# Order of TensorE's work for the shared experts and the slot table in the last layer's slot stage

### What does this kernel compute?

```python
weights, indices = _gate(xf, gw, gb)               # 4 of 32 experts for each token
cw = jnp.zeros((T, E), xf.dtype).at[jnp.arange(T)[:, None], indices].add(weights)
def body(y, p):
    w1e, b1e, w3e, b3e, w2e, b2e, we = p
    h = jax.nn.silu(xf @ w1e + b1e) * (xf @ w3e + b3e)
    return (y + we[:, None] * (h @ w2e + b2e), None)
y, _ = jax.lax.scan(body, y0, (w1, b1, w3, b3, w2, b2, cw.T))
z = jax.nn.silu(xf @ sw1 + sb1) * (xf @ sw3 + sb3) @ sw2 + sb2
return (y + z).reshape(shape)
```

### What was edited?

On TensorE, `hidden(3)` and `outputs(2)` stand ahead of the loop over the blocks. In the round of unit `g`, TensorE issues `hidden(g + 1)` in place of `hidden(g)` ahead of the round's first block, and `outputs(g)` behind the first block's table products, where the old order had `outputs(g - 1)` ahead of them. The last round (`b = 15`) has neither. All other engines keep their programs.

```diff
                     outputs(pe, 0)
                     hidden(pe, 2)
                     outputs(pe, 1)
+                    hidden(pe, 3)
+                    outputs(pe, 2)
                     for b in range(B):
-                        if b % 3 == 0:
-                            g = 3 + b // 3
-                            if g < 8:
-                                hidden(pe, g)
-                            outputs(pe, g - 1)
+                        g = 3 + b // 3
+                        if b % 3 == 0 and g + 1 < 8:
+                            hidden(pe, g + 1)
                         run(b, b % 2, b == 0, b == B - 1)
+                        if b % 3 == 0 and g < 8:
+                            outputs(pe, g)
                     return
```

### Where does the old version spend its time?

How to read it: one execution, slowest core, us unless ns; L and a number is a source line. 1 busy time by engine, 2 the same in 40 slices (tenths; PEclk the granted TensorE clock), 3 DMA queues, 4 the chain that set the end, 5 groups by cost and what they waited for, 6 DMA issues and landing times. The chain is left out here.

```text
span 1594.8 us, 31497 instructions
## 1 busy us (share of the span) xinstructions
PE 1205.6 (76%) x8039; PEld 845.9 (53%) x8041; DVE 999.7 (63%) x2404; ACT 702.1 (44%) x1377; POOL 654.3 (41%) x832
## 2 busy tenths in 40 slices
PE   3997379998848859947789977599736668989720
PEld 1665356675535534425667756377533346767510
DVE  4996623325769953896468845588678545555444
ACT  3885033342348854757068831488511013333200
POOL 3773042214647710310057731377400045555476
PEclk9997589998979979968979976699857779999855
DMA  4331232213611110012111100434111124345443
GB/s 140 118 118 65 73 122 64 66 50 115 186 41 40 33 60 1 0 33 79 29 33 35 31 13 1 151 118 155 65 37 60 62 58 132 122 132 114 107 125 112
DMA packets 110101, 123.30 MB, mean 77 GB/s; under 512 B 19555, under 2 KB 95180, under 8 KB 108876
## 3 DMA queue, kind: packets, MB, share of 16 engines
q1 hardware_dynamic: 98892, 92.00, 18.2%
q0 software_dynamic: 11136, 30.42, 7.3%
HBM read 89.85 MB, written 32.51 MB: 77 GB/s over the span
## 5 line engine op out<-in xcount | busy, mean ns | idle before, releaser
L357 POOL TENSOR_TENSOR a_t<-a_t,a_mx 128x512 f32<-128x512 f32 x256 | 267.3, 1050 | 124.9 <-DVE a_mx L375 116.4
L369 DVE TENSOR_TENSOR a_t<-a_ps,a_bias 128x512 f32<-128x512 f32 x256 | 169.4, 683 | 45.0 <-PE a_ps L501 41.1
L1349 PE MATMUL f_re_ps<-f_w_in,f_re_xT 128*128 x544 | 188.7, 471 | 0.0
L517 PE MATMUL a_ps<-ident,a_p 128*128 128x128 f32 x1024 | 170.2, 290 | 22.6 <-ACT a_p L453 12.4
L445 ACT ACTIVATE a_pT<-a_ps 128x512 f32<-128x512 f32 x256 | 152.7, 596 | 49.1 <-PE a_ps L517 47.7
L453 ACT ACTIVATE a_p<-a_t 128x512 f32<-128x512 f32 x256 | 160.3, 628 | 27.1 <-POOL a_t L357 26.5
L375 DVE TENSOR_REDUCE a_mx<-a_t 128x4 f32<-128x512 f32 x256 | 170.1, 676 | 0.0
L517 PEld LDWEIGHTS a_ps<-ident,a_p 128*128 128x128 f32 x1024 | 110.1, 143 | 87.6 <-issue 74.1
L1232 POOL DMA_INDIRECT f_re_xg<-f_rows_in,f_re_index x136 | 131.4, 966 | 54.7 <-issue 54.1
L1283 DVE TENSOR_TENSOR f_re_hin<-f_re_ps,f_bias 128x256 f32<-128x256 f32 (+1 forms) x136 | 68.4, 503 | 120.2 <-PE f_re_ps L1349 115.9
L1358 PE MATMUL f_re_ps<-f_w_out,f_re_hT 128*128 x512 | 135.0, 385 | 0.0
(11 more groups left out here) (305 smaller groups left out, 2268.3 us busy)
## 6 DMA issues: line engine op xcount, KB each, us to landing
f_rows_out<-f_re_y SPq DMA_DIRECT2D x136, 128.0 KB, 1.7
f_w_out<-in_L_w SPq DMA_DIRECT2D x16, 512.0 KB, 5.6
f_w_in<-in_L_w SPq DMA_DIRECT2D x8, 1024.0 KB, 5.2
a_kM<-in_ctxT SPq DMA_DIRECT2D x256, 16.0 KB, 1.6
a_vraw<-in_ctx SPq DMA_DIRECT2D x32, 128.0 KB, 2.1
f_w_in<-in_L_w SPq DMA_DIRECT2D x8, 512.0 KB, 3.8
f_rows_in<-f_np_xn SPq DMA_DIRECT2D x16, 256.0 KB, 2.1
a_kM<-a_KT SPq DMA_DIRECT2D x256, 16.0 KB, 1.7
```

The source lines that it names most:

```text
L357: nc.gpsimd.tensor_tensor(tc_, tc_, mx[:, c, :].unsqueeze(2).to_broadcast([P, T4, P]), ALU.subtract)\
L369: nc.vector.tensor_tensor(t_sb[:, c, :].rearrange("p (t s) -> p t s", t=T4), ps_s[:, c, :].rearrange("p (t s) -> p t s", t=T4), b.unsqueez ...
L517: last = nc.tensor.transpose(ps_t[turned_in(u, c)][:, t * P:(t + 1) * P], p_sb[:, c, t * P:(t + 1) * P], ident[:, :])
L1349: last = nc.tensor.matmul(PS[:, 2 + u, 0:FG], xT[:, u, d, :], w_in[:, one(expert(1)), d, :].rearrange("p o n -> p (o n)"), start=(d == 0), ...
```

### What were the times without the change?

| | us |
|---|---|
| median of 3 runs | 1599.07 (1597.87 to 1599.64) |
| the profiled execution's own time | 1596.59 |
| its span | 1594.8 |
| TensorE matmul busy in the span | 1205.6 (76%) |
| VectorE busy in the span | 999.7 (63%) |
| ScalarE busy in the span | 702.1 (44%) |
| GpSimd busy in the span | 654.3 (41%) |
| end of the slot stage's last copy (`token`, L1108) | 1295.6 from the span's start |

### What did the forecast say?

The prediction had VectorE waiting behind TensorE in the loop, then setting the stage itself at 7.2 us a round. Nearly all of 27.2 us goes, less about 2: 1599.1 - 25 = 1574 us, range 1570 to 1584.

### Faster or slower?

New time over old: 0.9831, so faster.

The changed kernel takes 1572.26 us (median of 4 runs, 1571.05 to 1575.88) against 1599.36 us before (4 runs, 1597.87 to 1603.33): a ratio of 0.9831, with a 95% interval of 0.9806 to 0.9855, or about 27 us less. The forecast was 1574 us in a range of 1570 to 1584.

What follows compares the result with a forecast made beforehand.

Steps and rivals of the forecast that it cites:

- VectorE and TensorE take turns instead of overlapping: Loop over the blocks, old order: VectorE stands still during TensorE's first and last second products, 23.9 + 3.3 us.
- TensorE's clock: First products in each round: with TensorE idling less, they fall from 5.1 to 3.4 us and the round to 6.8.
- nearly all of 27.2 us goes, less about 2 for meetings at the double buffers: VectorE's waits in the loop stage: 27.2 us nearly all removed, with about 2 us kept for double-buffer meetings.
- the gain should pass on: After the loop: routed experts start from the finished table, so its gain reaches the total; bias loads still land in time.
- The strongest way to no gain: Loop rounds with TensorE at the low clock throughout: 12.6 us against 13, about 1597 us, or 1600 with any delay.

### Why was the prediction right?

The main cause of the 27 us is that VectorE, the busier engine of the loop over the blocks, no longer stands behind TensorE. The loop goes in rounds. In each, VectorE makes one unit's gated product from the first products (the gate), adds the unit before it to X from the second products (the sums), and writes the one-hot arrays of three blocks. Before, the gates waited 23.9 us for the first products of four units, the sums 3.3 us for the last unit's second products, and the copy of the table 0.5 us. Afterwards VectorE waits 1.0 us in the whole loop, 0.3 for second products and 0.7 for the last table products. The stretch from the loop's first gate to the finished table fell from 67.4 to 39.0 us, of which VectorE works 38.0.

Point by point:

- *"VectorE and TensorE take turns instead of overlapping"*: shown. The old rounds took 12.5 to 13.5 us from gate to gate, the new ones 6.9, in which VectorE never stands idle. VectorE's work hardly changed (39.2 and 38.0 us busy in the stretch).
- *Both parts are needed*: the prediction moved the gate's input and the sums' input together and did not ask what each part brings. With the first products sooner and the second ones left behind them, the kernel took 1599.58 us, no gain (ratio 0.9997, 0.9985 to 1.0009): the gate's waits became the sums' waits, 27.2 us of them. With only the second products moved it took 1592.69 us. With the first products sooner and the second ones merely put ahead of them it took 1580.61 us, 19.0 us less than with the two pieces the other way round. In the kernel without a gain VectorE waited 6.6 us in each of three rounds for products whose operand had been ready for a round: TensorE ran them in their place in its program, behind a long piece that nobody wanted yet. The Trainium skill states that matmuls start and complete in program order on its page "PSUM — Partial Sum Buffer", section "Engine vs sequencer instructions"; the trace agrees.
- *TensorE's clock*: the prediction took the first products to fall from 5.1 to 3.4 us, because TensorE would no longer idle for half of the round. They took 3.6 to 3.7 us in the four rounds that have both pieces, at a granted clock of 1.00 where the old rounds had 0.74, and TensorE was busy for 6.1 us of such a round where 6.8 was forecast. How much of the gain this is was measured apart: the old order with filler products in TensorE's gaps, clock at 1.00, took 1591.63 us, 7.8 less, and its stretch 57.7 us. So of the 28.4 us that the stretch lost, about 9.7 are the price of the low clock under the old order, and about 18.7 are left to the order at a high clock. What the low clock would cost under the new order was not measured. The low level, 1.2 GHz, and the high one, 2.4 GHz, are the two states that the Trainium skill gives on "TensorE: Matmul & The Clock Gate", section "What's actually happening", with how busy the engine has been as what chooses between them; the trace agrees, with 39.0 us of matmuls in 67.4 us at a mean of 0.75, and 45.3 in 57.7 us at 1.00.
- *The term that was mis-sized*: "nearly all of 27.2 us goes, less about 2 for meetings at the double buffers". VectorE shows no wait for a buffer in the rounds; of the 27.2 us only 0.3 stayed. The prediction also left out a smaller gain: from the gate's start to the first block's one-hot arrays VectorE took 2.52 us before and 2.22 after, 0.3 us in each of four rounds. That the sums had been following the second products closely is inferred, but the kernels bear it out: with only the second products moved it was 2.24 us, and in the old order with TensorE at its high clock it stayed 2.52. Measured, the stretch lost 28.4 us where 25 were forecast; the time lost 27.1.
- *"the gain should pass on"*: shown. The last bias load was issued by 1261.5 us, ahead of the stage's end at 1273.2. The rest of the program took 299.2 us before and 300.9 after; it also took 301.0 us in the kernel with only the first products moved, whose table was not finished sooner (at 1296.9 us; 1295.6 before). So that difference does not come from the earlier finish; where it comes from was not looked into.
- *The strongest way to no gain*, a TensorE held at the low clock throughout, did not occur. The nearest case was the last full round, which has no first products to make: its second products ran at the low clock and took 3.75 us; it cost 0.3 us of waiting, since VectorE had other work first.

### What carries over to other kernels?

When two in-order engines feed each other in rounds, write down for the busier one what it needs next at each point, and order the other one's program so that nothing long stands between. Where both inputs come from the same queue, which of the two stands first can decide between no gain (1599.6 us here) and most of it (1580.6 us), so follow the next instruction's wait too before counting the first one as saved. Then price TensorE's clock apart: in the old order it idled in every round, and the first products that VectorE waited for took 5.1 to 5.8 us, where they took 3.67 at the high clock.

### What did the runs show of the hardware?

TensorE's clock changed with the order of its work although its instructions were the same. Over the loop stretch the mean grant was 0.75 in the old order, 0.70 with only the first products moved, 0.80 with only the second ones, 0.86 with the second ones put ahead, and 0.89 with the change. The mean hides where in the stretch the clock was low. With only the first products moved, the three middle rounds had 0.74 as in the old order; the lower mean comes from the last 16.9 us, at 0.50, where the old order had 0.78 in its last 15.6 us. TensorE's longest wait does not put the orders in line either: it was 3.6 us at a mean grant of 0.75, 2.6 at 0.70, 4.1 at 0.80, 2.6 at 0.86 and 3.5 at 0.89. What sets the clock in each round is left open here.

Filler products in the old order, 8 and twice 3 in each round, brought the grant to 1.00, and the kernel with 78 more matmuls was 7.8 us faster than the one without them. All four gate waits came to 4.02 us, where the old order had 5.52 to 6.26.
